# Row scores of two heads at a time, in both banks and under one signal

## The diff under test

A unit M now computes an even head and the odd head after it (in the first attention, two even and two odd heads), into both banks, and signals once. PE waits for the maxima of the whole unit before, and DVE signals once for both banks. In the second attention DVE takes the maxima of both banks in one operation, in the first still in two. There are half as many units M (32 in place of 64 for each sequence of the second attention, 16 in place of 32 in the first), and N uses bank 0 alone. The plan spreads the fewer units by the same weights.

```diff
-    units = 8 if windowed else 16
+    units = 4 if windowed else 8
...
-    UPT = 8 if windowed else 16
+    UPT = 4 if windowed else 8
...
                         if windowed:
-                            h = n % UPT // 2 * 4 + n % 2
                             lo = WINDOW if i == 0 else 0
-                            scores = psum[:, k % 2, :].rearrange("p (h c) -> p h c", h=2)[:, :, lo:]
-                            ins = dve.tensor_reduce(row_max[:, i, h:h + 3:2], scores, AX.X, ALU.max)
+                            h = n % UPT * 4
+                            for odd in range(2):
+                                scores = psum[:, odd, :].rearrange("p (h c) -> p h c", h=2)[:, :, lo:]
+                                ins = dve.tensor_reduce(row_max[:, i, h + odd:h + odd + 3:2], scores, AX.X, ALU.max)
                         else:
-                            h = n % UPT
-                            ins = dve.tensor_reduce(row_max[:, i, h:h + 1], psum[:, k % 2, :], AX.X, ALU.max)
+                            h = n % UPT * 2
+                            ins = dve.tensor_reduce(row_max[:, i, h:h + 2], psum[:, 0:2, :], AX.X, ALU.max)
                         ins.then_inc(max_done, 1)
...
-                        if k >= 2 or not first(it, c):
-                            pe.wait_ge(max_done, b * MU + k - 1)
-                        bank = psum[:, k % 2, :]
+                        if k >= 1 or not first(it, c):
+                            pe.wait_ge(max_done, b * MU + k)
+                        banks = [psum[:, odd, :] for odd in range(2)]
                         if windowed:
-                            pe.matmul(bank, cst["ident_bf"][:], window_bf[:, 0, :], start=True, stop=False)
+                            for bank in banks:
+                                pe.matmul(bank, cst["ident_bf"][:], window_bf[:, 0, :], start=True, stop=False)
                             for m in range(2):
-                                h = n % UPT // 2 * 4 + n % 2 + 2 * m
                                 lo = 0 if i else WINDOW
-                                ins = pe.matmul(bank[:, 2 * m * P + lo:2 * (m + 1) * P],
...
+                                for odd, bank in enumerate(banks):
+                                    h = n % UPT * 4 + odd + 2 * m
+                                    ins = pe.matmul(bank[:, 2 * m * P + lo:2 * (m + 1) * P],
...
                         else:
-                            h = n % UPT
-                            ins = pe.matmul(bank, stacked(q_stack, s, h, SROWS, slice(i * P, (i + 1) * P)),
-                                            stacked(k_stack, s, h, SROWS, slice(0, SEQ)), start=True, stop=True)
+                            for odd, bank in enumerate(banks):
+                                h = n % UPT * 2 + odd
+                                ins = pe.matmul(bank, stacked(q_stack, s, h, SROWS, slice(i * P, (i + 1) * P)),
+                                                stacked(k_stack, s, h, SROWS, slice(0, SEQ)), start=True, stop=True)
                         ins.then_inc(scores_done, 1)
                     elif kind == "N":
...
-                        pe.wait_ge(max_done, b * MU + k - 1)
+                        pe.wait_ge(max_done, b * MU + k)
```

More of the change, by code:

```diff
@@ L586, in unit @@
                         dve.tensor_copy(maxT[:, n * P:(n + 1) * P],
-                                        psum[0:2 * NH, k % 2, 0:P]).then_inc(max_done, 1)
+                                        psum[0:2 * NH, 0, 0:P]).then_inc(max_done, 1)
                     elif kind == "H":
@@ L674, in unit @@
                             for m in range(2):
-                                h = n % UPT // 2 * 4 + n % 2 + 2 * m
                                 lo = 0 if i else WINDOW
-                                ins = pe.matmul(bank[:, 2 * m * P + lo:2 * (m + 1) * P],
-                                                stacked(q_stack, s, h, SROWS, slice(i * P, (i + 1) * P)),
-                                                stacked(k_stack, s, h, SROWS, slice((i - 1) * P + lo, (i + 1) * P)),
-                                                start=False, stop=(m == 1))
-                        else:
-                            h = n % UPT
-                            ins = pe.matmul(bank, stacked(q_stack, s, h, SROWS, slice(i * P, (i + 1) * P)),
-                                            stacked(k_stack, s, h, SROWS, slice(0, SEQ)), start=True, stop=True)
+                                for odd, bank in enumerate(banks):
+                                    h = n % UPT * 4 + odd + 2 * m
+                                    ins = pe.matmul(bank[:, 2 * m * P + lo:2 * (m + 1) * P],
+                                                    stacked(q_stack, s, h, SROWS, slice(i * P, (i + 1) * P)),
+                                                    stacked(k_stack, s, h, SROWS, slice((i - 1) * P + lo, (i + 1) * P)),
+                                                    start=False, stop=(m == 1))
+                        else:
+                            for odd, bank in enumerate(banks):
+                                h = n % UPT * 2 + odd
+                                ins = pe.matmul(bank, stacked(q_stack, s, h, SROWS, slice(i * P, (i + 1) * P)),
+                                                stacked(k_stack, s, h, SROWS, slice(0, SEQ)), start=True, stop=True)
@@ L687, in unit @@
                         k = (n + 1) * UPT + n + (UPT // 2 + 1 if n < TPS - 1 else 0)
-                        pe.wait_ge(max_done, b * MU + k - 1)
+                        pe.wait_ge(max_done, b * MU + k)
                         pe.wait_ge(neg_ready, b * TPS + n + 1)
                         pe.sem_inc(passed, 1)
-                        pe.transpose(psum[0:2 * NH, k % 2, 0:P],
+                        pe.transpose(psum[0:2 * NH, 0, 0:P],
                                      neg_parts[:, n].rearrange("p c h -> p (c h)").bitcast(F32),
```

## The computation

```python
# first attention (16 heads of 16)
q = apply_rope(q, cos, sin)
k = apply_rope(k, cos, sin)
mask = (j <= i) & (i - j <= WINDOW_PER_SIDE)      # 128
scores = jnp.einsum('bqhd,bkhd->bhqk', q, k) * scale
scores = jnp.where(mask[None, None], scores, jnp.finfo(scores.dtype).min)
probs = jax.nn.softmax(scores, axis=-1)
out = jnp.einsum('bhqk,bkhd->bqhd', probs, v).reshape(b, s, -1)
...
# second attention (16 heads of 16)
scores = jnp.einsum('bqhd,bkhd->bhqk', q, k) * scale
weights = jax.nn.softmax(scores, axis=-1)
out = jnp.einsum('bhqk,bkhd->bqhd', weights, v)
```

## Where the time went without the edit

| | before |
|---|---|
| median of the timed executions | 2862.03 us |
| the profiled execution's own time | 2854.65 us |
| its span | 2852.9 us |
| busy over the span | PE 2320.9 us (81%), DVE 1528.1 us (54%), ACT 937.9 us (33%) |
| first attention, 220 to 820 us of the span | PE busy 535.12, DVE 291.16, ACT 176.23 us; granted clock 0.96 |
| second attention, 1630 to 2240 us | PE busy 534.84, DVE 431.61, ACT 264.06 us; granted clock 0.89 |
| row scores of the second attention (line 683) | 512 products, PE busy with them 224.7 us |
| PE idle before them for the maxima (line 571) | 26.5 us |

### Profiler output for the unedited kernel

How to read it: one execution, slowest core, us unless ns; L and a number is a source line. 1 busy time by engine, 2 the same in 40 slices (tenths; PEclk the granted TensorE clock), 3 DMA queues, 4 the chain that set the end, 5 groups by cost and what they waited for, 6 DMA issues and landing times. The chain is left out here.

```text
span 2852.9 us, 35859 instructions
## 1 busy us (share of the span) xinstructions
PE 2320.9 (81%) x11872; PEld 1478.0 (52%) x11872; DVE 1528.1 (54%) x3206; ACT 937.9 (33%) x1256; POOL 665.0 (23%) x602
## 2 busy tenths in 40 slices
PE   0788999989878884799995478888889933599997
PEld 0234444445557673688884133333333333488886
DVE  7444555545355554455553567777676434455553
ACT  0012222223421110355552014454444711355543
POOL 2011000110024332344552200000000026354543
PEclk9879999999988997899997659999997965799999
DMA  4534442243032101234324533332332051243422
GB/s 133 96 60 69 76 73 53 50 61 66 2 135 45 45 27 28 79 74 104 69 27 92 103 50 75 76 69 57 75 67 31 2 150 30 58 104 69 104 30 27
DMA packets 132644, 188.31 MB, mean 66 GB/s; under 512 B 36846, under 2 KB 82318, under 8 KB 128272
## 3 DMA queue, kind: packets, MB, share of 16 engines
q1 hardware_dynamic: 101776, 156.45, 24.2%
q0 software_dynamic: 30720, 29.99, 7.1%
HBM read 120.50 MB, written 69.60 MB: 67 GB/s over the span
## 5 line engine op out<-in xcount | busy, mean ns | idle before, releaser
L571 DVE TENSOR_REDUCE b_row_max<-banks 128x1 f32<-128x512 f32 x512 | 334.6, 687 | 123.9 <-PE banks L683 110.5
L492 ACT ACTIVATE b_probs<-banks 128x1024 f32<-128x1024 f32 x256 | 254.4, 1025 | 297.3 <-PE banks L719 296.0
L568 DVE TENSOR_REDUCE a_row_max<-banks 128x2 f32<-128x512 f32 (+1 forms) x256 | 157.6, 623 | 236.9 <-PE banks L677 232.7
L492 ACT ACTIVATE a_probs<-banks 128x1024 f32<-128x1024 f32 x128 | 130.1, 1024 | 360.7 <-PE banks L712 360.6
L683 PE MATMUL banks<-b_k_stack,b_q_stack 48*128 48x512 f32 x512 | 224.7, 543 | 26.8 <-DVE b_row_max L571 26.5
L683 PEld LDWEIGHTS banks<-b_k_stack,b_q_stack 48*128 48x128 f32 x512 | 86.7, 201 | 248.7 <-DVE b_row_max L571 220.8
L1299 PE MATMUL banks<-n_rowsT,n_fc_parts 128*128 128x512 f32 x768 | 182.8, 394 | 2.1 <-DVE n_rowsT L1199 2.1
L1299 PE MATMUL banks<-m_rowsT,m_fc_parts 128*128 128x512 f32 x768 | 182.3, 393 | 2.1 <-DVE m_rowsT L1199 2.1
L646 PE MATMUL banks<-a_zT,a_wqk 128*128 128x512 f32 x256 | 152.9, 692 | 31.7 <-DVE a_rows L537 20.3
L1314 PE MATMUL banks<-n_hid_parts,n_fc_parts 128*128 128x512 f32 x768 | 178.3, 391 | 0.0
L1314 PE MATMUL banks<-m_hid_parts,m_fc_parts 128*128 128x512 f32 x768 | 178.2, 391 | 0.0
(11 more groups left out here) (234 smaller groups left out, 4003.0 us busy)
## 6 DMA issues: line engine op xcount, KB each, us to landing
qk_parts<-a_parts SPq DMA_DIRECT2D x32, 512.0 KB, 2.8
m_fc<-in_fc SPq DMA_DIRECT2D x16, 1024.0 KB, 7.6
qk_parts<-b_parts SPq DMA_DIRECT2D x32, 512.0 KB, 2.8
n_fc<-in_fc SPq DMA_DIRECT2D x16, 1024.0 KB, 7.2
a_q_stack<-qk_parts SPq DMA_DIRECT2D x96, 128.0 KB, 5.6
a_k_stack<-qk_parts SPq DMA_DIRECT2D x96, 128.0 KB, 8.5
b_q_stack<-qk_parts SPq DMA_DIRECT2D x96, 128.0 KB, 4.4
b_k_stack<-qk_parts SPq DMA_DIRECT2D x96, 128.0 KB, 7.0
```

The lines of the kernel that those rows point to most:

```text
L492: act.activation(probs[:, r % 2, s, :], psum[:, 2 + 2 * (n % 2):4 + 2 * (n % 2), :].rearrange("p a c -> p (a c)"), ACT.Exp, scale=SCALE).t ...
L568: ins = dve.tensor_reduce(row_max[:, i, h:h + 3:2], scores, AX.X, ALU.max)
L571: ins = dve.tensor_reduce(row_max[:, i, h:h + 1], psum[:, k % 2, :], AX.X, ALU.max)
```

## Forecast, written ahead of the run

PE was taken to bound both attentions. Gains of 40 us in the first and 10 us in the second, 50 us off 2862, gave 2812 us, 8 times in 10 between 2765 and 2862.

## On the chip

The kernel now needs 0.89% more time.

The change took 2891.11 us (median of four runs, 2880.2 to 2895.86) against 2863.74 us for the kernel before: a ratio of 1.0089, with a 95% interval of 1.0053 to 1.0124. The kernel became slower by 0.9%, about 27 us.

The account below looks back on a forecast made before the run.

Parts of the forecast that it names:

- joint reduction: Second attention, DVE: one reduction of 1024 elements should take about 1.22 us, 0.15 less than two.
- two row-score units: First attention, PE: two units M paired go from 1.6 to about 1.0 us, 77 us in all; half kept, 40.
- A pair in turn: Second attention: DVE idles while PE fills both banks, so a pair costs 1.22 + 0.5 + 0.1, about 1.8 us.
- Paired row products at 0.5 us: Second attention, PE: pairs at 0.5 us, against 0.44 us busy for each single product, free at most 97 us.
- The turns of 1.8 us: Second attention: about 1.8 us for each pair as PE and DVE alternate, against 1.6 us of PE work between pairs.
- a gain of 10 us: Second attention's whole term: about 1 us kept for each pair of rounds later in a sequence, counted as 10 us.
- The strongest way to the other side: Second attention: PE no longer a unit ahead of DVE, first attention's gain eaten; about 2900 us, slower given chance 0.15.
- the hidden reduction: Second attention, in the slower case: a DVE reduction comes into view, costing 0.3 us for each of 256 pairs.
- 40 us of matmul overlap: In the slower case: a gain of 40 us from matmul overlap that still counts against the loss.

## Looking back

### Why the prediction was wrong

The prediction was 2812 us, faster by 50, in a range of 2765 to 2862 and with 0.70 for faster. The kernel took 2891.11 us, 27 us slower, outside the range.

The main cause of the loss is in the second attention, where one signal for both banks takes away the double buffer. DVE cannot reduce while PE fills, and PE cannot fill while DVE reduces: 1.22 us and 0.60 us in turn. With the same products in pairs at the same places and the same two reductions, one signal in place of two cost 50 us (2911.7 against 2861.5). The second cause is the order: row products put two by two, each with its own bank and signal, cost 33 us over products spread singly (2861.5 against 2828.4). The joint reduction itself is a gain of 20 us (2891.1 against 2911.7), and with the first attention paired alone the kernel was 27 us faster (2828.4 against 2855.9). The sum, 50 + 33 - 20 - 27, is 36 us; the change was 27 us slower than the kernel before. The run of the change was not taken beside the others, and the kernel before alone read from 2837 to 2880 us. By each kernel's ratio to the kernel before of its own set the four are about 56, 34, -40 and -25 us. Which parts lose and which gain, and that the joint signal costs more than the order, holds either way; the joint reduction is worth 20 to 40 us, the others are good to some 10.

Point by point:

- In the first attention two row-score units were to go from 1.6 to about 1.0 us on PE, and half of that was kept, 40 us. Right in kind. PE's busy time there fell by 45 to 50 us over seven sequences, but its idle time rose by 24 to 26 as it waited for both banks, and the stage gained 25.2 us (14 to 25 over seven profiled executions). The term was at least 15 us too large.
- The joint reduction was to take about 1.22 us, 0.15 less than two. It took 1.224. But the 0.15 came from two single times added, and two in succession overlap and took 1.29 us on DVE, so it saved only 0.07 to 0.08 us a pair.
- A pair in turn was to cost about 1.8 us, with 0.1 of it for signals. It cost 1.82 where PE's granted clock was 0.96 and also late in a sequence: DVE had nothing for 0.60 us, 0.50 of it PE's two products. Where PE does nothing but these products its clock was at 0.50, the two products took 0.80 us in place of 0.50, and a pair cost 2.11 us. The prediction did not price the part ahead of the first exponentiation, where nothing hides the turns; it took 14.5 us more.
- Paired row products at 0.5 us were to free at most 97 us of PE in the second attention. That bound was read off the busy time of the row products alone, 0.44 us each. In seven sequences that busy time fell by 56 us and PE's by 14, partly since single row products ran beside the S products (those of the transposed scores) of the other half of the partitions, and partly since the granted clock was lower (0.90, before 0.93). With the reductions cut to half in both kernels and the clock equal (0.95), the row products were busy 39 us less and PE 16 us less, and 14.5 us of these came back as idle time: pairs took 486.5 us and single products 487.9.
- The turns of 1.8 us were set against 1.6 us of PE work between pairs, and the second attention was counted as a gain of 10 us. This is the step that failed: it was 58.3 us slower. No row shows the 1.6 us, and one mean figure was the wrong measure. PE's work from one pair to the next was 0.73 us at one place and filled the whole 1.82 us at the next, and each short gap cost a wait of up to 1.2 us. The wait of the row products for the maxima grew from 14.3 to 53.8 us in seven sequences, and PE's idle time by 50.4 us in all.
- PE was said to bound both attentions. In the second that held only in part: with single products, halving the reductions took 38.6 us off it.
- The strongest way to the other side was "PE can no longer be a unit ahead of DVE", at about 2900 us and with a chance of 0.15. The mechanism is the one that happened. That its time came near is partly luck: it priced the hidden reduction at 77 us and set 40 us of matmul overlap against it, with nothing left of the first attention's gain, while that gain stayed, the joint signal cost 50 to 56 us, and the order cost some 33.
- The order of the units was in none of the terms. In seven sequences it cost 23.5 us, 12.4 of PE's busy time and 11.1 of idle time. PE's waits at the unit that turns the maxima (N) and right behind it rose from 6.0 to 19.3 us.

Two places of the Trainium skill bear on this. The page "TensorE: Matmul & The Clock Gate", section "Packing small matmuls — row/col tiling", says that matmuls start and end in program order, so that one increment on the last of several tiles is sound. No run here tests the order of the ends; the trace shows the two row products of a pair side by side in 0.50 us. With one signal the consumer then learns of the first bank no sooner than of the second, and this case shows what that costs. The Trainium skill's page "Perfetto Trace Analysis", section "Optimizing Scalar/DVE Operations", says that "Grouping and performing larger operations can improve throughput if the engine is saturated", and that where such an engine is not saturated but causes bubbles elsewhere, smaller pieces may end the work sooner. DVE was busy for 327.6 of the 559.3 us of the seven sequences, so the second sentence is the one that applies, and two banks signalled apart were worth 50 us. Yet the larger reduction saved 20 us too, as it lay in the turns.

What stays open: the granted clock of the seven sequences fell from 0.93 to 0.90, and no run tells what of the 36.5 us is the lower clock and what are the waits that let it fall. How the order's 33 us divide between clock, waits and lost overlap was not settled either. And no run separates the two sides of the joint signal, DVE that waits for both products and PE that waits for both maxima.

### What to carry to other kernels

One signal and one operation over both halves of a double buffer make a single buffer of it: before joining them, add the producer's fill to the consumer's time, and compare that sum with every gap between the units, not with their mean. Read what a cheaper instruction frees from the engine's busy time in the stretch, not from its own group's, since products on different halves of the partitions may already hide beside others. Pairing paid in the first attention, where the pairs stood 4.4 us apart on average (494.8 us for 112), and cost in the second, where they stood 2.5 us apart (559.3 us for 224) and a turn took 1.82.

### What I had not expected of the hardware

A PE that only waits and fills was granted half the clock (0.50) ahead of the loop in both kernels. In the change that added 0.29 us to each pair; what it cost the kernel before, where two heads took 1.57 us, was not measured. Products of no use between the pairs brought the clock to 0.96 and the pair to 1.82 us, but the first sequence behind them then ran 6 us longer, at a clock of 0.57 at its start against 0.75, so that nothing was left of it.

PE's busy time is not a fixed amount of work. With single products in the second attention it was 461.4 us over the seven sequences, and 435.2 with the reductions cut to half, for the same products at the same granted clock of 0.95.
